# DLRM tower with a CIN: the next tile's layer 1 in one row of TensorE passes instead of four places

## What was changed

One table of places is changed. A key is the pair behind which passes of the next tile's layer 1 are placed, a value the parts placed there: parts 0 to 3 are the chunks (three passes each), part 4 is the single pass of the squares that ends the sum. Only TensorE's program reads it.

```diff
-L1_AT = {4: (0,), 6: (1,), 9: (2,), 11: (3, 4)}
+L1_AT = {11: (0, 1, 2, 3, 4)}
```

## The computation

```python
e = jnp.stack([tbl_0[ids[:, 0]], ..., tbl_31[ids[:, 31]]], axis=1)   # 1024 x 32 fields x 32
# CIN, LAYER_SIZE = [128, 128]
x0 = prev = e
for W in (filter_0, filter_1):
    z = jnp.einsum('bhd,bmd->bhmd', x0, prev).reshape(b, h * m, d)
    prev = relu(jnp.einsum('bpd,pn->bnd', z, W[0]));  outs.append(prev)
z = jnp.sum(jnp.concatenate(outs, axis=1), axis=-1)                  # 1024 x 256
h = jnp.concatenate([z, dense_ctx], axis=1)                          # 1024 x 272
h = jnp.maximum(h @ W_top1 + b_top1, 0.0)
h = jnp.maximum(h @ W_top2 + b_top2, 0.0)
y = h @ W_top3
```

## Where the time went without the edit

| what | before |
|---|---|
| kernel time, median | 1679.71 us |
| profiled execution, its time | 1679.61 us |
| profiled execution, its span | 1677.8 us |
| VectorE / ScalarE / GpSimd busy share | 92% / 85% / 88% |
| chain that ended last | PE 96%, POOL 2%, issue 1%, ACT 1% |
| TensorE waits for ScalarE on `a_bank` (matmul and weight load) | 0.3 and 4.9 us in all |
| TensorE weight loads wait for VectorE on `d_bank` | 1.1 us in all |
| 858.3 to 868.4 us, busy of 10.10 us | PE 10.10, DVE 9.81, ACT 7.50, POOL 9.63 |
| granted TensorE clock in that stretch | 1.00 |

### Profiler output for the unedited kernel

One profiled execution on the slowest core, in us unless ns is written; L12 is line 12 of the kernel. 1 busy time (PEld: TensorE's weight loads), 2 busy tenths in 40 slices (PEclk: granted clock), 3 DMA queues, 4 the chain that ended last, 5 costly groups with the idle time before them and its releaser, 6 DMA issues.

```text
span 1677.8 us, 29352 instructions
## 1 busy us (share of the span) xinstructions
PE 1636.2 (98%) x7213; PEld 1344.1 (80%) x7213; DVE 1541.6 (92%) x4891; ACT 1425.2 (85%) x4733; POOL 1475.7 (88%) x1158
## 2 busy tenths in 40 slices
PE   0999999999999999999999999999999999999999
PEld 0888888888888888888888888888888888888876
DVE  1899999999999999999999999999999999999995
ACT  4888888888888898888988888888888889889895
POOL 7899899998999989999899989999899997877873
PEclk9999999999999999999999999999999999999999
DMA  3322222212221222221322222222222122132100
GB/s 78 82 75 70 61 90 71 73 58 66 95 62 59 76 74 69 75 72 49 100 70 59 69 62 90 72 74 59 70 89 63 59 74 77 60 98 68 47 2 1
DMA packets 77992, 113.99 MB, mean 68 GB/s; under 512 B 11641, under 2 KB 28569, under 8 KB 77818
## 3 DMA queue, kind: packets, MB, share of 16 engines
q1 hardware_dynamic: 69626, 107.89, 19.4%
q0 software_dynamic: 8192, 4.21, 2.8%
HBM read 93.57 MB, written 6.30 MB: 60 GB/s over the span
## 4 chain that ended last, share of the span: by engine, by line
PE 96%; POOL 2%; issue 1%; ACT 1%; DVE 0%; DMA 0%; DVEq 0%
PE a_bank L974 14%; PE d_bank L974 14%; PE a_bank L975 14%; PE a_bank L976 14%; PE d_bank L976 14%; PE d_bank L975 14%; PE l_bank L957 3%; PE l_bank L959 3%; PE l_bank L958 3%; POOL landing L400 2%; PE l_bank L965 1%; DVE mixed L820 0%; PE z_bank L1074 0%; ACT scaled L541 0%; PE x_bank L916 0%
## 5 line engine op out<-in xcount | busy, mean ns | idle before, releaser
L541 ACT ACTIVATE scaled<-a_bank,e_ring 128x128 f32<-128x128 f32 x4096 | 1177.1, 393 | 205.6 <-PE a_bank L976 199.3
L820 DVE SCALAR_TENSOR_TENSOR mixed<-d_bank,e_ring,scaled 128x128 f32<-128x128 f32 x4096 | 1130.4, 340 | 77.9 <-ACT scaled L541 62.4
L404 POOL TENSOR_TENSOR pair<-mixed 128x512 f32<-128x512 f32 x512 | 659.6, 1304 | 105.4 <-DVE mixed L820 90.6
L974 PE MATMUL a_bank<-w1h,p_hi 128*128 128x512 f32 x1024 | 402.8, 393 | 0.6 <-ACT scaled L541 0.3
L974 PE MATMUL d_bank<-w1h,p_hi 128*128 128x512 f32 x1024 | 399.5, 390 | 0.0
L975 PE MATMUL a_bank<-w1l,p_hi 128*128 128x512 f32 x1024 | 399.4, 390 | 0.0
L976 PE MATMUL a_bank<-w1h,p_lo 128*128 128x512 f32 x1024 | 399.3, 390 | 0.0
L976 PE MATMUL d_bank<-w1h,p_lo 128*128 128x512 f32 x1024 | 399.1, 390 | 0.0
L975 PE MATMUL d_bank<-w1l,p_hi 128*128 128x512 f32 x1024 | 398.9, 390 | 0.0
L404 POOL TENSOR_TENSOR a_sum<-pair 128x512 f32<-128x512 f32 x256 | 332.4, 1298 | 20.1
L400 POOL DMA_INDIRECT landing<-in_tbl,ids_all x256 | 246.0, 961 | 46.9 <-issue 14.3
(11 more groups left out here) (195 smaller groups left out, 1124.7 us busy)
## 6 DMA issues: line engine op xcount, KB each, us to landing
xb<-x_rows SPq DMA_DIRECT2D x310, 256.0 KB
z_stack<-sq_hi SPq DMA_DIRECT2D x124, 64.0 KB, 7.7
landing<-in_tbl,ids_all POOLq DMA_INDIRECT x256, 4.9
x_rows<-x_t SPq DMA_DIRECT2D x32, 128.0 KB, 2.1
x_four<-x_rows SPq DMA_DIRECT2D x16, 256.0 KB
z_stack<-sq_lo SPq DMA_DIRECT2D x62, 64.0 KB, 2.8
x_rows<-x_t SPq DMA_DIRECT2D x32, 64.0 KB, 2.0
landing<-in_wt SPq DMA_DIRECT2D x1, 512.0 KB, 6.4
```

The costliest lines, as they stand in the source:

```text
L404: nc.gpsimd.tensor_tensor(out_, in0, in1, ALU.add).then_inc(pool_summed, 1)
L541: last = nc.scalar.activation(scaled[:, at % (2 * HALF), h * N:(h + 1) * N], a_bank[a_no(t, at)][:, h, :], ACT.Copy, scale=e_ring[:, t % ( ...
L820: last = nc.vector.scalar_tensor_tensor(out=mixed[:, slot, cols], in0=d_bank[d_no(t, at)][:, h, :], scalar=e_ring[:, t % (2 * TPB), field: ...
L974: nc.tensor.matmul(o, p_hi[:, par, cols], hi, start=True, stop=False)
```

## On the chip

New time over old: 1.0246, so slower.

The changed kernel takes 1721.23 us (median of 4 runs, 1720.37 to 1721.70), against 1679.72 us for the kernel before on the same chip: a ratio of 1.0246, 95% interval 1.0233 to 1.0258, so 41.5 us slower. The profiled execution took 1721.55 us, its span is 1719.8 us, and TensorE's granted clock stayed at 1.0.

What follows compares the result with a forecast made beforehand. TensorE, busy 98% of the span, was taken as the bound. Losses of 20 us (ordinary tiles), 24 us (squares) and 12 us (scalar copies) sum to 56 us; the forecast was 1733 us, 8 times in 10 between 1702 and 1768.

Steps and rivals of the forecast that it cites:

- No pass removed, a full TensorE, so no gain and a question of banks: Whole kernel: TensorE hardly waits, so no gain; whether VectorE and ScalarE keep up between pairs 5 and 11; faster 2%.
- VectorE's times stay, and its chain from pair 12 to pair 8 has no gap: VectorE starts pair 12 only after ScalarE scales it, at 847.44, then works with hardly a gap to 866.49.
- About 0.5 us in an ordinary tile: Pair 11's `a_bank` is written at 867.2, 0.5 us late, after ScalarE splits the last chunk and scales pair 9.
- 0.4 us of lateness of VectorE's pair 7: Pair 10's `d_bank` needs VectorE's pair 7, done near 865.4 against 865.1 wanted: 0.4 us late with the signal.
- the total of 20 us: Ordinary tiles together: some 40 tiles losing about 0.5 us each, 20 us.
- 1.5 us in each of 16 tiles with squares: ScalarE's two squares behind pair 7 add some 1.2 us; about 1.5 us lost in each of 16 tiles, 24 us.
- 12 us for the seven tiles with copies of scalars: Seven tiles with copies of scalars lose up to the 2.04 us of the nine passes each, 12 us.
- The strongest way to no loss: Quicker signals and buffers, VectorE starting pair 12 sooner, no bank late: 1680 us; within 0.2% was given 8%.

## Looking back

### Why the prediction was right, and which of its steps failed

The forecast was 1733 us (1702 to 1768) and a slower kernel; 1721.23 us was measured, 41.5 us above the 1679.72 of the kernel before. The cause was right in kind: TensorE waits for banks because its neighbours run late. Which engine ends last, and what a tile with squares costs, was not.

**Main cause.** TensorE loses 0.51 us in an ordinary tile because, without a break ahead of pairs 7 and 10, it comes to their `d_bank` before VectorE has added the pairs 4 and 7 that are still in it. In the trace those two waits are 0.25 and 0.19 us. Moving 0.60 us of VectorE's work (the sum of layer 1) from behind pair 1 to behind pair 8, with the thirteen passes left in one row, took the kernel from 1721.23 to 1690.82 us and the loss of the ordinary tile to 0.00. A needless instruction that holds VectorE for 0.20 us behind pair 1 added 0.19 us to that tile (1735.85 us); one that holds ScalarE for 0.20 us behind pair 2 added 0.01 (1722.35 us).

**No pass removed, a full TensorE, so no gain and a question of banks.** Right. TensorE was busy 98% of the span at 0.227 us a pass; the nine passes had been the 2.04 us in which the others caught up.

**VectorE's times stay, and its chain from pair 12 to pair 8 has no gap.** Right: in the changed kernel's trace VectorE works from 842.74 to 865.9 without a gap, and is then idle for 2.02 us, during the row of thirteen passes.

**About 0.5 us in an ordinary tile.** The size is right (0.51), the step behind it isn't. The prediction took ScalarE's split of the last chunk and its pair 9 as what ends last, so that pair 11's `a_bank` would be 0.5 us late, with 0.4 us of lateness of VectorE's pair 7 inside that. The trace shows no wait at an `a_bank` in such a tile; the time goes in two waits for VectorE, 0.25 us at pair 7's `d_bank` and 0.19 us at pair 10's, 0.44 in all. The one at pair 7 wasn't in the sum at all. They also push pair 11 back, which gives ScalarE the time that it seemed to lack: it ends pair 9 near 861.24, and TensorE comes to pair 11's `a_bank` at 861.46, 0.22 us later. The two engines were nearly level, so it is in part luck that the size came out. So it is with the total of 20 us: the 43 tiles without squares ahead of the last five lost 20.7, seven of them only 0.29 each. With nine passes behind pair 9 and four behind pair 11 the kernel still lost 0.32 us in such a tile, at pair 7 (1702.80 us), which no late `a_bank` of pair 11 could explain.

**1.5 us in each of 16 tiles with squares** (ScalarE squares 128x512 elements twice behind pair 7 there). This is the term that was mis-sized: 14 of them lost 0.92 us each, 12.9 us and not 24; the 15th, among the last tiles, lost 0.93, and the 16th is the very first tile. The prediction added ScalarE's extra time almost whole to the 0.5 us of an ordinary tile. The two squares do hold ScalarE for 1.06 us, but they cost 0.41 us more than the ordinary 0.51, as ScalarE otherwise ends pair 8 some 0.7 us before TensorE needs its bank for pair 10. With chunk 0 alone put back behind pair 4 (1688.68 us) VectorE's part is gone and ScalarE's is left: 0.39 us a tile.

**12 us for the seven tiles with copies of scalars.** Wrong: these are seven of the tiles with squares, counted twice, and they lose 0.90 us against 0.94 for squares alone. The copies cost nothing on top in this kernel.

**What was left out.** The last five of the 62 tiles between the first and the very last lose 6.2 us in all. In four of them VectorE also splits weights of the top layers behind pair 4, for 0.68 us or, in the last, 1.40, and the trace shows TensorE held up at the `d_bank` of pairs 7, 8, 9 and 10: 1.23 to 1.62 us a tile. It is the same wait with more of VectorE's work ahead of it; no kernel was run with that work moved. Another 2.1 us come at the start and in the first tile, 1.0 of them before it. So 36 us forecast for squares and copies were 13, and about 8 us were not forecast: the prediction's sum of 56 us stands against 41.9. The forecast of 1733 us was also 3 us below that sum, which gives 1736.

**The strongest way to no loss**, a backlog cleared during the long row, so that VectorE starts pair 12 sooner, didn't happen. VectorE did clear its backlog, and then had to wait for ScalarE's pair 12, which waits for TensorE: it started pair 12 1.28 us behind ScalarE's start, in the kernel before and in the changed one. Pair 12's results come from behind the row whatever was finished ahead of it.

**What would mend the row.** Only another order was tried; there is no room for more `d_bank`s. The kernel has 2 `a_bank`s, 3 `d_bank`s and 3 others, each of 512 floats a partition. The Trainium skill's page "PSUM — Partial Sum Buffer", in its specifications, gives 8 banks of that size in each partition; that is all of them, and no run here tested it.

### What to carry to other kernels

Passes of a full TensorE that don't depend on the busy neighbours are worth as much as breathing space as they are as work: put them ahead of the pair at which the consumer's backlog reaches the number of buffers, and count consumer time up to exactly that pair, since its idle time later in the period gives nothing back. Walk the ring pair by pair, as one early wait moves every later one. An instruction added to a neighbour costs its length only where that engine is already the late one (0.20 us cost 0.19 on VectorE); elsewhere first take off the time by which its bank came free too soon (1.06 us of squares on ScalarE cost 0.41). Where the passes can't be moved, moving the consumer's own optional work behind that pair does the same: 0.60 us of it gave back 30 of 41 us here.

### What the runs showed of the hardware

A VectorE `scalar_tensor_tensor` of 128x128 elements with both tensor operands in SBUF took 1.62 us (median of 64), from 0.275 to 1.78. In 62 of the 64 it ended 0.15 or 0.16 us behind the GpSimd `tensor_tensor` (SBUF to SBUF) that was running. A `tensor_scalar` of the same size that read PSUM took 0.27 to 0.28 us in all 64, in 11 of which such a GpSimd instruction was running. The Trainium skill's page "SBUF — State Buffer", section "Who interferes with whom", says that a VectorE instruction with two SBUF inputs contends with a GpSimd instruction that reads SBUF, and one with at most one such input, outside the 2-port perf modes, doesn't. The two kernels agree with both halves. VectorE's time went straight into the kernel's here: with the first instruction the kernel took 1807.60 us, with the second 1735.85. The two differ in the operation and by one pair in their place as well as in what they read.

A TensorE pass that was held up by a bank was followed by the next one 0.305 to 0.343 us later (median 0.336, 119 times in the changed kernel) and not 0.227, though the next had no bank to wait for. So even a short wait cost some 0.1 us more than itself.
